# Searching three row groups ahead, and ranking the next but one inside the softmax, in a sparse graph-attention kernel

**Profile.** One profiled execution on the slowest core, in us unless ns is written; L12 is line 12 of the kernel. 1 busy time (PEld: TensorE's weight loads), 2 busy tenths in 40 slices (PEclk: granted clock), 3 DMA queues, 4 the chain that ended last, 5 costly groups with the idle time before them and its releaser, 6 DMA issues.

```text
span 311.7 us, 4167 instructions
## 1 busy us (share of the span) xinstructions
PE 239.5 (77%) x1222; PEld 167.2 (54%) x1222; DVE 206.1 (66%) x895; ACT 181.1 (58%) x217; POOL 192.9 (62%) x204
## 2 busy tenths in 40 slices
PE   3997674569688998998379889973998698277693
PEld 3994351252436665584257456733673666267652
DVE  3355283825667899689358997694679477946264
ACT  1127565559969697887908788886487740050000
POOL 6365036467666714787877667787774787577700
PEclk9999687655978799599857995997599759555779
DMA  7999899999999999999985999999698322211402
GB/s 283 410 384 408 339 434 412 417 412 404 404 406 413 388 355 415 377 399 384 399 315 198 369 373 354 386 382 367 220 336 306 90 55 76 76 48 41 121 10 77
DMA packets 17436, 93.85 MB, mean 301 GB/s; under 512 B 4480, under 2 KB 6942, under 8 KB 13312
## 3 DMA queue, kind: packets, MB, share of 16 engines
q1 hardware_dynamic: 7632, 77.84, 63.5%
q0 software_dynamic: 7712, 10.69, 11.3%
q10 hardware_dynamic: 2064, 4.99, 4.1%
HBM read 89.12 MB, written 6.82 MB: 308 GB/s over the span
## 4 chain that ended last, share of the span: by engine, by line
POOL 26%; PE 19%; DMA 19%; DVE 13%; issue 13%; ACT 7%; SPq 1%; POOLq 0%; ACTq 0%; DVEq 0%
POOL colsall L462 16%; DMA adjt<-adj 10%; POOL colsall L469 10%; PE psS L595 7%; DMA colsall<-table,xindex 6%; ACT bitsall L781 5%; PE psO L626 3%; PE psW L567 3%; DMA table<-bitsall 2%; PE psO L634 2%; PE psO L644 1%; PE psS L593 1%; PE psE L616 1%; DVE cand L981 1%; DVE cand L959 1%
## 5 line engine op out<-in xcount | busy, mean ns | idle before, releaser
L462 POOL DMA_INDIRECT colsall<-table,index x96 | 101.5, 1058 | 67.3 <-DVE index L1015 40.6
L781 ACT ACTIVATE bitsall<-adjt 128x4096 bf16<-128x4096 int32 x32 | 115.4, 3606 | 10.3 <-DMA adjt<-adj 10.3
L469 POOL DMA_INDIRECT colsall<-table,xindex x64 | 66.7, 1042 | 21.7 <-issue 18.9
L595 PE MATMUL psS<-bitsall,bitdiag 128*128 128x512 bf16 x256 | 80.0, 469 | 0.0
L595 PEld LDWEIGHTS psS<-bitsall,bitdiag 128*128 128x128 bf16 x256 | 26.3, 113 | 43.3 <-issue 28.9
L959 DVE MAX8 cand<-psS 128x8 f32<-128x128 f32 x128 | 28.2, 282 | 21.3 <-PE psS L595 21.3
L1118 DVE SCALAR_TENSOR_TENSOR xall<-colsall,pnorm,xall 128x128 f32<-128x128 f32 x96 | 26.0, 346 | 0.3
L847 ACT ACTIVATE prob<-leak 128x64 f32<-128x64 f32 x8 | 2.0, 256 | 40.4 <-DVE leak L1097 40.4
L616 PE MATMUL psE<-pk,pick 128*128 128x47 f32 x128 | 19.0, 323 | 7.0 <-DVE pick L1032 7.0
L616 PEld LDWEIGHTS psE<-pk,pick 128*128 128x128 f32 x128 | 18.3, 227 | 10.4 <-DVE pick L1032 10.0
L626 PE MATMUL psO<-spread,pickT 128*128 128x13 f32 x64 | 14.3, 369 | 12.2 <-DVE spread L1075 12.2
(11 more groups left out here) (150 smaller groups left out, 376.3 us busy)
## 6 DMA issues: line engine op xcount, KB each, us to landing
adjt<-adj SPq DMA_DIRECT2D x32, 2048.0 KB, 10.0
xall<-x SPq DMA_DIRECT2D x8, 512.0 KB, 12.6
out<-xall SPq DMA_DIRECT2D x8, 512.0 KB
colsall<-neighT ACTq DMA_DIRECT2D x4, 512.0 KB, 7.9
colsall<-neighT SPq DMA_DIRECT2D x4, 512.0 KB, 9.4
colsall<-table,index POOLq DMA_INDIRECT x96, 5.4
colsall<-table,xindex POOLq DMA_INDIRECT x64
table<-bitsall ACTq DMA_DIRECT2D x3, 320.0 KB, 11.6
```

Of the source, the lines that this page charges most:

```text
L462: nc.gpsimd.indirect_dma_start(cols[b][:, r, j, :], None, table[:, :], bass.IndirectOffsetOnAxis(ap=index[g % 2][:, r, j:j + 1], axis=0), ...
L469: nc.gpsimd.indirect_dma_start(cols[b][:, e // CH, J + e % CH, :], None, table[:, :], bass.IndirectOffsetOnAxis(ap=xindex[:, e:e + 1], axi ...
L595: last = nc.tensor.matmul(psS[b][:], bitdiag[:, k, :], bits[c][:, k * CELL:(k + 1) * CELL], start=False, stop=k == NK - 1)
L781: nc.scalar.activation(bits[t % NB], adjt[t % NA][:], ACT.Relu, accum_out=adjsum[:, t:t + 1]).then_inc(adj_read, 1)
```

**Old kernel.**

- median of 3 runs (lowest to highest): 314.61 us (313.47 to 316.01)
- the profiled execution, its time / its span: 313.41 us / 311.7 us
- PE, DVE, ACT, POOL busy (share of the span): 239.5 (77%), 206.1 (66%), 181.1 (58%), 192.9 (62%) us
- POOL gathers of first neighbours (L462), x96: 101.5 us, mean 1058 ns; 40.6 us of idle time ended by DVE's index (L1015)
- POOL gathers of further neighbours (L469), x64: 66.7 us, mean 1042 ns
- ACT, mask to bf16 (L781), x32: 115.4 us, mean 3606 ns
- transfer of one mask tile, issue to landing: 10.0 us
- chain that ended last, largest shares: POOL 26%, PE 19%, DMA 19%, DVE 13%

**Computes.**

```python
h = jnp.maximum(_layernorm(x), 0.0)
neib_att = jnp.tanh(neigh @ Wn1 + bn1) @ Wn2 + bn2      # 4096 x 32
value = neigh @ Wv + bv                                 # 4096 x 128
x_att = jnp.tanh(h @ Wx1 + bx1) @ Wx2 + bx2             # 4096 x 32
ws = leaky_relu(x_att @ neib_att.T, 0.01)               # 4096 x 4096
ws = softmax(where(adj > 0, ws, -9e15), axis=1)
out = x + concatenate([h @ Wfx + bfx, ws @ value], axis=1)
```

**Change tried.** The main loop is rotated by one stage. Iteration i now handles the search of group i+3, and the ranking and decoding of i+2, whose cells were found in the iteration before; scores of i come first, `rank` of i+2 stands between the two halves of the softmax and `decode` behind them. `rank` is cut in two: its first half is the new function `split`. The prologue handles groups 0 to 2 up to their indices, and scores and softmax of group 0. The search of group 3 begins there. Two copies of picked rows move from ACT to DVE (a new `keep_picked` there), the loads of x and the stores of results are issued at other points, and the square roots of two later blocks stand inside the gathers of groups 2 and 3.

```diff
@@ -395,11 +395,11 @@
                 load_adj(t)
                 if t in (R, R + 1):
                     load_x(t - 1)
-                if t % R == 1 and t >= 2 * R and t // R + 3 < G:
-                    load_x(t // R + 3)
-                if t >= 17 and t % R == 1:
-                    store((t - 17) // R)
-            for g in range(R, G):
+                if t in (9, 11, 13):
+                    load_x((t + 1) // 2)
+                if t >= 20 and t % R == 0:
+                    store((t - 20) // R)
+            for g in range(R - 1, G):
                 store(g)
             sp.wait_ge(flag_ready, 1)
             incomplete = sp.value_load(flag[0:1, 0:1], min_val=0, max_val=1)
@@ -472,13 +472,13 @@
 
                 if g >= NCB:
                     pool.wait_ge(mixed, g - NCB + 1)
-                if g in (3, 5):
-                    roots((0, 1, 3, 5).index(g) + 1)
                 for i, (r0, r1) in enumerate(PARTS[g]):
                     if i == 1:
                         roots(g + 1)
                     pool.wait_ge(index_ready, PARTS_BY[g] - len(PARTS[g]) + i + 1)
                     for r in range(r0, r1):
+                        if r == 2 and g in (2, 3):
+                            roots(g + 1)
                         if r == 2 and g == G - 1:
                             others()
                         own(r)
@@ -677,42 +677,58 @@
             make_q(0)
             search(3)
             place_extra(0)
-            search(R)
             pick_extra(0)
             turn_x(1)
-
-            for i in range(-1, G):
-                f = i + 2
-                if i >= 0 and exists(i + 1):
-                    place_extra(i + 1)
-                if exists(f):
-                    search(R * f + 1)
-                if i >= 0 and exists(i + 1):
-                    pick_extra(i + 1)
-                if exists(i):
+            search(R)
+            search(R + 1)
+            wide_x(1)
+            search(R + 2)
+            turn_tx(1)
+            make_q(1)
+            search(R + 3)
+            turn_x(2)
+            place_extra(1)
+            search(2 * R)
+            pick_extra(1)
+            wide_x(2)
+            search(2 * R + 1)
+            search(2 * R + 2)
+            spread_scores(0)
+            turn_tx(2)
+            make_q(2)
+            search(2 * R + 3)
+            turn_x(3)
+            search(3 * R)
+
+            for i in range(G):
+                n = i + 3
+                if i > 0:
                     spread_scores(i)
                 if i == G - 1:
                     check()
                     keep_warm(10)
                     pe.wait_ge(prod_ready, G)
                     keep_warm(8)
-                if exists(f):
-                    search(R * f + 2)
-                    wide_x(f)
-                if exists(i):
-                    give_back(i)
+                if exists(n):
+                    search(R * n + 1)
+                give_back(i)
                 if i == G - 1:
                     keep_warm(6)
-                if exists(f):
-                    search(R * f + 3)
-                if exists(i):
-                    mix(i)
-                if exists(f):
-                    turn_tx(f)
-                    make_q(f)
-                if exists(f + 1):
-                    search(R * (f + 1))
-                    turn_x(f + 1)
+                if exists(n):
+                    wide_x(n)
+                    search(R * n + 2)
+                mix(i)
+                if exists(i + 2):
+                    place_extra(i + 2)
+                if exists(n):
+                    turn_tx(n)
+                    search(R * n + 3)
+                    make_q(n)
+                if exists(i + 2):
+                    pick_extra(i + 2)
+                if exists(n + 1):
+                    turn_x(n + 1)
+                    search(R * (n + 1))
 
             pe.wait_ge(flag_ready, 1)
             incomplete = pe.value_load(flag[0:1, 0:1], min_val=0, max_val=1)
@@ -824,8 +840,7 @@
 
             def keep_picked(g):
                 act.wait_ge(picked, g + 1)
-                if g >= 2:
-                    act.wait_ge(prodx_ready, g - 1)
+                act.wait_ge(prodx_ready, g - 1)
                 nc.scalar.activation(got[g % 2][:], psPick, ACT.Copy).then_inc(got_ready, 1)
 
             def extra_rows(g):
@@ -859,30 +874,50 @@
             read_adj(3)
             read_adj(R)
             normalise(1)
-            keep_picked(0)
             read_adj(R + 1)
-
-            for i in range(-1, G):
-                f = i + 2
-                if exists(f):
-                    copy_T(f)
-                    read_adj(R * f + 2)
-                if i >= 0 and exists(i + 1):
-                    keep_picked(i + 1)
+            copy_T(1)
+            read_adj(R + 2)
+            tanh_hid(1)
+            copy_txT(1)
+            read_adj(R + 3)
+            normalise(2)
+            read_adj(2 * R)
+            copy_T(2)
+            read_adj(2 * R + 1)
+            extra_rows(0)
+            read_adj(2 * R + 2)
+            tanh_hid(2)
+            copy_txT(2)
+            exponentials(0)
+            read_adj(2 * R + 3)
+            normalise(3)
+            read_adj(3 * R)
+            read_adj(3 * R + 1)
+            copy_T(3)
+            read_adj(3 * R + 2)
+
+            for i in range(G):
+                n = i + 3
+                if i > 0:
+                    exponentials(i)
+                if exists(n):
+                    read_adj(R * n + 3)
+                if exists(n + 1):
+                    read_adj(R * (n + 1))
+                    normalise(n + 1)
+                if exists(n):
+                    tanh_hid(n)
                 if exists(i + 1):
                     extra_rows(i + 1)
-                if exists(i):
-                    exponentials(i)
-                if exists(f):
-                    read_adj(R * f + 3)
-                if exists(f + 1):
-                    normalise(f + 1)
-                    read_adj(R * (f + 1))
-                if exists(f):
-                    tanh_hid(f)
-                    copy_txT(f)
-                if exists(f + 1):
-                    read_adj(R * (f + 1) + 1)
+                if exists(n):
+                    copy_txT(n)
+                if exists(n + 1):
+                    read_adj(R * (n + 1) + 1)
+                if exists(i + 2):
+                    keep_picked(i + 2)
+                if exists(n + 1):
+                    copy_T(n + 1)
+                    read_adj(R * (n + 1) + 2)
 
             act.wait_ge(flag_ready, 1)
             incomplete = act.value_load(flag[0:1, 0:1], min_val=0, max_val=1)
@@ -958,7 +993,7 @@
                     w = CELL // SEG
                     nc.vector.max(cand[:, r, 8 * s:8 * s + 8], psS[t % 2][:, s * w:(s + 1) * w]).then_inc(cells_kept, 1)
 
-            def rank(g, part):
+            def split(g, part):
                 r0, r1 = PARTS[g][part]
                 n, t0 = r1 - r0, R * g + r0
                 q = PARTS_BY[g] - len(PARTS[g]) + part
@@ -973,6 +1008,11 @@
                     dve.wait_ge(bits_split, 2 * q + k + 1)
                     nc.vector.tensor_tensor(cand[:, r0:r1, (k + 1) * NC:(k + 2) * NC], have, topbits[:, r0:r1].bitcast(f32),
                                             ALU.subtract).then_inc(rest_ready, 1)
+
+            def rank(g, part):
+                r0, r1 = PARTS[g][part]
+                t0 = R * g + r0
+                q = PARTS_BY[g] - len(PARTS[g]) + part
                 dve.wait_ge(rest_ready, 2 * q + 2)
                 for r in range(r0, r1):
                     nc.vector.max(code[:, r, 0:8], cand[:, r, :]).then_inc(ranked, 1)
@@ -1032,6 +1072,10 @@
                     nc.vector.scalar_tensor_tensor(pick[b][:, r, :], colno[:], pk[:, R * g + r, PKS:PKS + 1], passed[:, r, :],
                                                    ALU.is_ge, ALU.subtract).then_inc(pick_ready, 1)
 
+            def keep_picked(g):
+                dve.wait_ge(picked, g + 1)
+                nc.vector.tensor_copy(got[g % 2][:], psPick).then_inc(got_ready, 1)
+
             def extra_index(g):
                 b = g % 2
                 dve.wait_ge(got_ready, g + 1)
@@ -1184,6 +1228,7 @@
             prepare_bias()
             split_bias()
             cells(1)
+            split(0, 0)
             rank(0, 0)
             decode(0, 0)
             left_half(0)
@@ -1192,52 +1237,84 @@
             moments(2)
             cells(3)
             shifts(1)
+            shifts(2)
+            split(0, 1)
             rank(0, 1)
             keep_q(0)
             decode(0, 1)
-
-            for i in range(-1, G):
-                f = i + 2
-                if exists(i + 1):
-                    extra_places(i + 1)
-                if exists(f):
-                    cells(R * f)
-                if exists(i):
+            extra_places(0)
+            keep_picked(0)
+            extra_index(0)
+            cells(R)
+            cells(R + 1)
```

(93 more changed lines are left out.)

**Effect.** New time over old: 1.0335, so slower.

| | before | after |
|---|---|---|
| median of 4 runs (lowest to highest), us | 314.38 (313.47 to 316.01) | 326.28 (322.75 to 334.26) |
| the profiled execution, its time / its span, us | 313.41 / 311.7 | 327.52 / 325.8 |

The ratio is 1.0335, with a 95% interval of 1.0227 to 1.0444. The forecast was 304 us, with 295 to 313 us as the range. Some executions took clearly longer than the fastest of the same kernel; the ratios leave those out, the medians and ranges hold them, so that the change costs 11.9 us by the medians and 10.5 us by the ratio.

The account below looks back on a forecast made before the run. The prediction took GpSimd's gathers to set the end, some 26 us a group. Index waits of 3.97 + 3.65 + 2.36 = 10.0 us off 314.6 gave 304.6, with perhaps a microsecond more 304 us; range 295 to 313 us.

Parts of the forecast that it names:

- GpSimd's waits of 3.97, 3.65 and 2.36 us for the index of groups 4, 6 and 7: Before the first gathers of groups 4, 6 and 7: GpSimd's waits for VectorE's index would go, saving 10.0 us.
- The 12 to 14 us: On VectorE, from the landed extra gathers to the index: 12 to 14 us instead of 23.6, with decoding behind the softmax.
- the subtraction, 314.6 less 10.0: Whole kernel: the three index waits taken from 314.6 us give 304.6 us, perhaps a microsecond less from earlier tiles.
- The way to the other side that was named: In the loop: VectorE and PE wait for each other, iterations of some 31 us delay every index; about 318 us.
- The end stayed: From the first gather of group 7 to the end of the span: 42.6 us, forecast to stay.
- The wait before group 2, to be left almost whole: Before group 2's first gather: GpSimd's 10.06 us wait stays almost whole, as the transfers bring the tiles no sooner.

**Why the prediction was wrong.**

The rotation was forecast to save 10.0 us. By the medians it cost 11.9 us (326.28 us against 314.38; ratio 1.0335, interval 1.0227 to 1.0444).

**The waits went, and the time did not follow.** The forecast was that GpSimd's waits of 3.97, 3.65 and 2.36 us for the index of groups 4, 6 and 7 would go, as the index is written in the middle of an iteration instead of at its end. They went, and GpSimd was busy with the group before when these indices came. The 12 to 14 us that were estimated from the product with the extra gathers to the index were right too, 13.8 us in iteration 2 (177.56 to 191.37 us); only that product now began 21.0 us later than before. The step that failed is the subtraction, 314.6 less 10.0: it took it that nothing else would hold GpSimd and that the loop would start and end when it did before. A group of gathers needs two lists, the index for its first 12 gathers and the row numbers of the further neighbours for the other 8, and only the first was followed. The rotation moved the index forward, but left the placing, picking and numbering of the further neighbours at the border of the iteration, behind the sums of the older group and beside the scores of the next one. Their numbers came 17.5 to 27.0 us behind the index instead of 6.7 to 12.5, and the gathers between last 15.6 us, in the last group 7.8 us. The square roots, which the change put in the middle of the gathers of groups 2 and 3, and the moments they wait for were put at nothing as well.

**The main cause of the loss** is that these other inputs of GpSimd came late, in two places. Up to the first further gather of group 2, 14.1 us were lost (151.17 us against 137.12). From there to the first further gather of group 7, the 10.0 us of index waits were gone, but 9.2 us of new waits had come, 1.61 and 5.18 us for row numbers of groups 4 and 7 and 2.44 us for moments. The profiled span ended 14.1 us later.

For the second place an experiment bears the row numbers out. With only the list made earlier, inside the iteration, the further gathers of group 2 began at 150.95 us, as late as ever; but GpSimd, which had waited 6.8 us for row numbers, waited for none, it began the further gathers of group 7 at 281.44 us instead of 291.01, and the chain that ended last was its own again (33%, after the change 4%). The kernel took 320.72 us (317.40 to 323.98) instead of 326.28 (322.75 to 334.26), with 314.86 us for the kernel before on the chip of that run and 314.38 us on the other. That is 5.6 us, about half of the loss by the medians, and it is not a size to rely on: with the same list early, the roots at their old place and the queries of group 2 copied early, the kernel took 325.15 us.

**At the first place one wait hid another.** After the change GpSimd's longest new wait was 9.86 us for moments that its square roots needed, in the middle of group 2. With the roots put back alone the kernel took 328.21 us, no less: GpSimd waited 8.45 us for the row numbers at the same place. With both mended the further gathers of group 2 started at 143.25 us, 7.9 us sooner, but the kernel took 320.41 us, no less than with the row numbers alone. So these two waits explain where GpSimd stood, but taking both away did not shorten the kernel: the chain then ran over TensorE and VectorE.

**The way to the other side that was named had the direction right, and not the mechanism.** It said that VectorE and TensorE would wait for each other and iterations of 31 us would hold GpSimd at every index, at 318 us. The chain did move to these two engines, from 32% to 69%. But only the first step from index to index was longer, 38.2 us instead of 26.9 (34.8 us in a second profile of the same instructions); the later ones were 26.0 to 30.7 us, where they had been 26.9 to 33.6, and behind group 2 GpSimd waited for no index more than 0.3 us.

Behind TensorE's waits, of 0.5 to 2.3 us, its granted clock was 0.57 to 0.66 for 8 to 11 us. With these waits filled by matmuls of no use it was 0.97 from 150 to 180 us, where it had been 0.78, and the kernel took 319.81 us (ratio 1.0190, 1.0143 to 1.0237). So low clock is likely a second part of the time. It overlaps with the first: either mending left GpSimd without waits for VectorE of more than 0.3 us from 142 us on, and both ended near 320 us. That the rotation brought it is not shown, for the kernel before had 0.53 and 0.54 for 9.3 and 7.1 us as well and was not run with its waits filled.

**The end stayed, but for the late row numbers.** From the first gather of group 7 to the end of the span the forecast kept 42.6 us; it was 48.4 us after the change, and 5.5 of the 5.8 us more lie ahead of the further gathers of that group, where GpSimd waited 5.18 us. A longer end shows where that wait is gone. With row numbers and roots both mended, GpSimd reached the further gathers of group 7 at 277.84 us, about as early as before (277.24 us), and the span still ended 5.4 us later, over a chain of TensorE and VectorE without a gather. In the rotated order the sums and result of group 5 stand behind the index of group 7, so that more of their work is left when the last index is written.

**The wait before group 2, to be left almost whole,** grew from 10.06 to 13.27 us.

What stays open: the other half. Copying the queries of group 2 early gave 316.29 us once and 327.40 us once, and together with the two other mendings 325.15 us; ranking behind the softmax instead of inside it changed nothing (326.73 us). In the order as rotated, the pace of VectorE and TensorE (index to index 24 to 32 us, with little change in the work) and that of GpSimd (26.1 us for 20 gathers) are so near each other that mending one wait shows the next. No single edit that was run gives back all, and the early row numbers and the filled waits were not run together.

**What to carry to other kernels.**

When a stage is moved forward, follow every input of the engine that bounds the kernel, not the one it was seen waiting for: here the first list came in time, and the second later behind it than the 15.6 us of work that bridges them. A wait seen in a trace can cover a second one of the same length, so take away one, the other, and both. In a software pipeline with in-order engines count also its filling and draining: with one stage more of lookahead the first step took 38.2 us here instead of 26.9, and from the last index to the end it was 52.8 us instead of 43.6.

**What the runs showed of the hardware.**

Matmuls of no use went with a faster kernel: with them in TensorE's waits the granted clock from 150 to 180 us was 0.97 instead of 0.78, and 326.28 us became 319.81.

The same instructions also ran at another pace from one execution to the next. With only the last group's places moved, everything up to the index of group 7 was as after the change, and yet that index came 10.0 us sooner in the profile (262.93 us against 272.96); the granted clock from 150 to 180 us was 0.92 in the one and 0.78 in the other.

Among the four runs of the kernel after the change the longer time always has the lower mean granted clock: 322.75 us with 0.791, 325.05 with 0.787, 327.52 with 0.783, 334.26 with 0.768. The same order holds in the four runs with the roots put back (324.40 us with 0.797 to 331.45 with 0.776) and with the queries copied early (316.29 with 0.809 to 327.40 with 0.768), but not in the four with early row numbers alone (317.40 with 0.797, 322.72 with 0.803). Whether the clock makes the time or the waits the clock was not tried.
